# Moving weight copies, two expert loads and a transpose in a fused attention and expert kernel

## What was changed

Which pairs are copied ahead changes (two more of chunk 1, one fewer of chunks 2 and 3); 42 pieces stay 42. The eight pieces of the K stage are all issued after x tile 15; four of them stood after tile 11. The four pieces of the output projection move into V and Q. Weight tiles 40 to 47 share buffers 7 to 9, and the expert loads of experts 0 and 1, which go to SBUF that buffers 0 to 6 held, are issued in Q ahead of tile 40. Indices of padding rows in sorted tiles 8 to 17 and 20 to 22 are put out of bounds, so that the gather skips them. In the output projection transposes, logits, prefix and the choice of experts each come one output group or so earlier. Nothing that is stored changes.

```diff
--- before.py
+++ after.py
@@ -36,7 +36,7 @@
 RS = 16 * 416 * 2
 EARLY = [2, 5, 8, 11, 14, 17]
 LATE = [7, 15, 17, 18, 19, 20, 21, 22]
-CAST_FROM = [4, 6, 3, 3, 3]
+CAST_FROM = [4, 4, 4, 4, 3]
 CAST = [(c, e) for c in range(NC) for e in range(CAST_FROM[c], NE)]
 PIECES = [(c, e, h) for c, e in CAST for h in range(2)]
 NSTG = 4
@@ -47,6 +47,22 @@
 
 
 G_K, G_V, G_Q, G_O, G_E = 0, 64, 128, 160, 192
+
+
+def w_buf(seq):
+    return seq % NR if seq < 40 else 7 + (seq - 40) % 3
+
+
+def w_count(seq):
+    return sum(w_buf(i) == w_buf(seq) for i in range(seq + 1))
+
+
+def w_total(i):
+    return sum(w_buf(seq) == i for seq in range(48))
+
+
+def w_last(i, seq):
+    return max(k for k in range(seq) if w_buf(k) == i)
 
 
 def buf(e):
@@ -242,7 +258,7 @@
 
     def landed(self, c, e):
 
-        return 16 * (5 + (1 if e < 4 else 0) + c * (2 if e < len(EARLY) else 1))
+        return 16 * (w_total(buf(e)) + (1 if e < 4 else 0) + c * (2 if e < len(EARLY) else 1))
 
     def stage(self, n):
 
@@ -295,12 +311,12 @@
         def proj(G, seq, c):
 
             ps = self.ps[G % NB]
-            te.wait_ge(self.d_w[seq % NR], 16 * (seq // NR + 1))
+            te.wait_ge(self.d_w[w_buf(seq)], 16 * w_count(seq))
             self.bank_free(te, G)
             xh = self.xlnT[c // 2]
             lo = (c % 2) * CH
             for dc in range(ND):
-                mm = te.matmul(ps[:, :], self.wr[seq % NR][:, dc, :], xh[:, dc, lo:lo + CH],
+                mm = te.matmul(ps[:, :], self.wr[w_buf(seq)][:, dc, :], xh[:, dc, lo:lo + CH],
                                start=(dc == 0), stop=(dc == ND - 1))
             mm.then_inc(S("mm"), 1)
 
@@ -398,13 +414,12 @@
         for i in range(32):
             o_group(i)
             t = i // 4
-            if t >= 2 and i % 4 == 1:
-                prefix(t - 2)
+            if t >= 1 and i % 4 == 1:
+                transpose2(t - 1)
             if t >= 1 and i % 4 == 2:
-                transpose2(t - 1)
+                logits(t - 1)
             if t >= 1 and i % 4 == 3:
-                logits(t - 1)
-        prefix(6)
+                prefix(t - 1)
         transpose2(7)
         logits(7)
         prefix(7)
@@ -886,11 +901,11 @@
             v.drain()
             for q in range(4):
                 o_out(4 * t + q)
-                if q > 0:
-                    stats2(t, q - 1)
-                if q == 2 and t >= 2:
+                stats2(t, q)
+                if q == 0 and t >= 2:
                     place(t - 2)
-            stats2(t, 3)
+                if q == 2 and t >= 1:
+                    choose(t - 1)
             moments2(t)
             if t + 1 < NTO:
                 add_bias(t + 1)
@@ -901,8 +916,6 @@
                 v.tensor_scalar(out=self.xln2[t % 2][:, 1024:D], in0=self.x1[t % 4][:, 1024:D],
                                 scalar1=sm["rstd2"][:, t:t + 1], scalar2=sm["negm2"][:, t:t + 1],
                                 op0=ALU.mult, op1=ALU.add).then_inc(S("xln2b"), 1)
-            if t >= 1:
-                choose(t - 1)
         place(6)
         v.wait_ge(S("tr2"), 2 * NTO)
         v.wait_ge(S("lg"), NTO - 1)
@@ -972,7 +985,8 @@
         v.tensor_scalar(out=sm["wrap"][:, :], in0=sm["dst0"][:, :], scalar1=1024.0, scalar2=-1024.0,
                         op0=ALU.is_ge, op1=ALU.mult)
         v.drain()
-        v.tensor_add(out=sm["idx"][:, :], in0=sm["dst0"][:, :], in1=sm["wrap"][:, :]).then_inc(S("idx"), 1)
+        v.tensor_add(out=sm["idx"][:, 0:8], in0=sm["dst0"][:, 0:8], in1=sm["wrap"][:, 0:8]).then_inc(S("idx"), 1)
+        v.tensor_add(out=sm["idx"][:, 18:20], in0=sm["dst0"][:, 18:20], in1=sm["wrap"][:, 18:20])
         v.tensor_scalar(out=sm["cj"][:, :], in0=sm["ej"][:, :], scalar1=float(NE - 1), scalar2=None, op0=ALU.min)
         v.tensor_scalar(out=sm["inv"][:, :], in0=sm["map"][:, 0, :], scalar1=-16384.0, scalar2=16384.0,
                         op0=ALU.mult, op1=ALU.add)
@@ -983,6 +997,10 @@
                         op0=ALU.mult, op1=ALU.add)
         v.drain()
         v.tensor_add(out=sm["tab"][:, 0:NS], in0=sm["cj"][:, :], in1=sm["st"][:, :]).then_inc(S("tab"), 1)
+        v.tensor_add(out=sm["wrap"][:, :], in0=sm["wrap"][:, :], in1=sm["inv"][:, :])
+        v.drain()
+        for a, b in ((8, 18), (20, NS)):
+            v.tensor_add(out=sm["idx"][:, a:b], in0=sm["dst0"][:, a:b], in1=sm["wrap"][:, a:b])
         v.tensor_add(out=sm["dst"][:, :], in0=sm["dst0"][:, :], in1=sm["inv"][:, :]).then_inc(S("dst"), 1)
         v.tensor_tensor(out=sm["skip"][:, 0, :], in0=sm["se"][:, NE:2 * NE], in1=sm["early"][:, :], op=ALU.is_gt)
         v.tensor_tensor(out=sm["skip"][:, 1, :], in0=sm["se"][:, NE:2 * NE], in1=sm["early"][:, :], op=ALU.is_le)
@@ -1073,6 +1091,9 @@
                 return G_V + (seq - 16) * 4 + 4
             return G_Q + (seq - 32) * 2 + 2
 
+        def load0(e):
+            g.dma_start(out=self.wbuf(buf(e), 0), in_=self.e_w[0][NE - 1 - e]).then_inc(self.d_w[buf(e)], 16)
+
         left = list(PIECES)
 
         def piece():
@@ -1085,26 +1106,30 @@
             if seq < 3:
 
                 g.wait_ge(*self.x_read(seq + 1))
+            if seq == 40:
+                g.wait_ge(S("mm"), done_with(34))
+                load0(0)
+                g.wait_ge(S("mm"), done_with(36))
+                load0(1)
             if seq >= NR:
-                g.wait_ge(S("mm"), done_with(seq - NR))
+                g.wait_ge(S("mm"), done_with(w_last(w_buf(seq), seq)))
             if seq < 16:
                 src = self.w_k[KORD[seq]]
             elif seq < 32:
                 src = self.w_v[seq - 16]
             else:
                 src = self.w_q[KORD[seq - 32]]
-            g.dma_start(out=self.wr[seq % NR][:, :, :].rearrange("p a b -> p (a b)"),
-                        in_=src).then_inc(self.d_w[seq % NR], 16)
+            g.dma_start(out=self.wr[w_buf(seq)][:, :, :].rearrange("p a b -> p (a b)"),
+                        in_=src).then_inc(self.d_w[w_buf(seq)], 16)
             if seq == NR - 1:
                 g.dma_start(out=sm["gw"][:, :, :].rearrange("p a b -> p (a b)"),
                             in_=self.g_w).then_inc(self.d_cst, 16)
-                for t in (11, 15):
-                    g.wait_ge(*self.x_read(t))
-                    for _ in range(4):
-                        piece()
-            if 18 <= seq < 42:
+                g.wait_ge(*self.x_read(15))
+                for _ in range(8):
+                    piece()
+            if 18 <= seq < 44:
                 piece()
-            if seq in (18, 22, 26, 28, 30, 32):
+            if seq in (18, 20, 22, 24, 26, 28, 30, 32):
                 piece()
             if seq in (29, 33, 37, 41):
                 n = (seq - 29) // 4
@@ -1116,8 +1141,7 @@
 
         lim_w = g.to_reg(NE * 128 - 1)
 
-        def load0(e):
-            g.dma_start(out=self.wbuf(buf(e), 0), in_=self.e_w[0][NE - 1 - e]).then_inc(self.d_w[buf(e)], 16)
+        lim_t = g.to_reg(TO - 1)
 
         def load(c, e, late):
 
@@ -1136,10 +1160,9 @@
         g.wait_ge(S("qr"), 8)
         for i in range(4):
             g.wait_ge(self.d_xi[i], 16 * (1 + (i < 2)))
-        for e in range(4):
+        for e in range(2, 4):
             load0(e)
-        while left:
-            piece()
+        assert not left
         for i in range(4):
             g.wait_ge(self.d_x1[i], 64)
         for i in range(2):
@@ -1155,8 +1178,8 @@
 
         def gather(j):
             g.indirect_dma_start(out=self.xg[j][:, :], out_offset=None, in_=self.x2d,
-                                 in_offset=bass.IndirectOffsetOnAxis(ap=sm["idx"][:, j:j + 1], axis=0)
-                                 ).then_inc(self.d_xg[j], 16)
+                                 in_offset=bass.IndirectOffsetOnAxis(ap=sm["idx"][:, j:j + 1], axis=0),
+                                 bounds_check=lim_t, oob_is_err=False).then_inc(self.d_xg[j], 16)
 
         for j in range(8):
             gather(j)
```

## What the kernel has to compute

```python
def attn(X):                                  # X is layernorm(x), 4 x 2048 x 2048 fp32
    Q, K, V = jnp.split(X @ W_in.T + b_in, 3, axis=-1)
    Q, K = rope(Q, D // 2), rope(K, D // 2)
    A = jnp.sum(K / max(norm(K), 1e-12) * V, axis=-2)
    return (A[:, None, :] * Q) @ W_out.T + b_out + X

def ffn(x):                                   # x is layernorm of the layer before, 8 experts, top 2
    logits = x @ gate_w.T
    top_w, top_i = jax.lax.top_k(logits, 2)
    gates = scatter(softmax(top_w), top_i)
    return jnp.einsum('te,eto->to', gates, jnp.einsum('td,edo->eto', x, expert_w) + expert_b)

x = x + attn(layernorm(x))
x = x + ffn(layernorm(x))
```

## The kernel as it stood

| what | before |
|---|---|
| median of 3 | 1340.59 us (1340.57 to 1343.83) |
| the profiled execution | 1339.3 us, span of its slowest core (5) 1337.8 us |
| TensorE busy | 1125.5 us (84%) |
| queue of GpSimd, share of the 16 DMA engines | 66.3% |
| queue of SyncE | 17.9% |
| moved, mean | 244.54 MB, 183 GB/s |
| mean granted clock, core 5 | 0.930 |

### Its profile

The page is one execution under the profiler, slowest core; times in us unless marked ns, Lnnn a source line. Parts: engine busy times, 40 slices in busy tenths (PEclk is TensorE's granted clock), DMA queues, the critical chain, the costliest instruction groups (busy, mean ns, idle before and its releaser), DMA issues.

```text
span 1337.8 us, 17650 instructions; the slowest of 8 cores (1317.9 to 1337.8 us)
## 1 busy us (share of the span) xinstructions
PE 1125.5 (84%) x5963; PEld 550.2 (41%) x5963; DVE 399.2 (30%) x854; ACT 303.5 (23%) x360; POOL 260.3 (19%) x312
## 2 busy tenths in 40 slices
PE   1977799999999999999995393987899799697891
PEld 1433344444444444444442142644444344343450
DVE  4364322233844444530363166111000101001112
ACT  4454424352000000122331231322201211111120
POOL 2000010010010000100100001443242643524431
PEclk9988899999999999999998696988999799799896
DMA  9959996688999999990599935999989999899776
GB/s 231 239 142 167 173 146 98 116 117 157 121 139 120 135 130 143 126 165 1 195 184 138 237 144 186 305 198 195 181 194 217 300 248 250 274 229 276 259 220 220
DMA packets 59889, 244.54 MB, mean 183 GB/s; under 512 B 12077, under 2 KB 22512, under 8 KB 50976
## 3 DMA queue, kind: packets, MB, share of 16 engines
q0 software_dynamic: 33152, 157.93, 66.3%
q1 hardware_dynamic: 25504, 77.10, 17.9%
q10 hardware_dynamic: 1152, 8.39, 1.7%
HBM read 371.61 MB, written 80.22 MB: 338 GB/s over the span
## 4 chain that ended last, share of the span: by engine, by line
PE 52%; DMA 30%; another core or an unknown queue 5%; issue 4%; ACT 3%; DVE 2%; POOL 2%; DVEq 1%; POOLq 0%; SPq 0%; ACTq 0%
PE ps L303 38%; DMA yd<-stg,dst 15%; PE ps L351 5%; DMA xg<-x2d,idx 5%; PE ps L471 4%; DMA ring<-e_w,wid 3%; DMA xs<-x_all 3%; DMA tsin<-sinT 2%; PE ptr L471 1%; POOL yd L1169 1%; POOL ring L1131 1%; DMA bcol<-b_col 1%; PE ptr L434 1%; ACT stg L643 1%
## 5 line engine op out<-in xcount | busy, mean ns | idle before, releaser
L303 PE MATMUL ps<-xlnT,wr 128*128 128x512 bf16 x2560 | 564.7, 384 | 13.2 <-ACT xlnT L518 13.2
L303 PEld LDWEIGHTS ps<-xlnT,wr 128*128 128x128 bf16 x2560 | 252.3, 99 | 321.0 <-issue 28.3
L471 PE MATMUL ps<-ring,xg 128*128 x1264 | 247.4, 352 | 26.8 <-ACT stg L643 12.5
L471 PEld LDWEIGHTS ps<-ring,xg 128*128 128x128 bf16 x1264 | 123.4, 101 | 131.0 <-issue 53.5
L1169 POOL DMA_INDIRECT yd<-stg,dst x115 | 119.2, 1036 | 227.7 <-ACT stg L643 208.3
L351 PE MATMUL ps<-wo,yT 128*128 128x512 bf16 x512 | 115.9, 384 | 1.3 <-ACT yT L589 1.3
L1040 DVE TENSOR_TENSOR xc<-xc,y 128x832 f32<-128x832 f32 x16 | 16.5, 1033 | 318.7 <-DMA y<-yd 318.7
L471 PE MATMUL ptr<-ring,xg 128*128 x384 | 75.3, 352 | 11.8 <-DMA ring<-e_w,wid 11.8
L643 ACT ACTIVATE stg<-ps,gs 128x416 f32<-128x416 f32 (+1 forms) x79 | 45.9, 601 | 169.6 <-DMA yd<-stg,dst 143.8
L764 DVE SCALAR_TENSOR_TENSOR pb<-ps,bcol,kT 128x512 bf16<-128x512 f32 x64 | 47.9, 750 | 110.6 <-PE ps L303 110.6
L351 PEld LDWEIGHTS ps<-wo,yT 128*128 128x128 bf16 x512 | 49.5, 99 | 59.2 <-issue 4.5
(11 more groups left out here) (175 smaller groups left out, 735.3 us busy)
## 6 DMA issues: line engine op xcount, KB each, us to landing
e_wb<-e_w POOLq DMA_DIRECT2D x32, 832.0 KB, 19.8
xs<-x_all SPq DMA_DIRECT2D x16, 1024.0 KB, 16.1
y<-yd SPq DMA_DIRECT2D x32, 416.0 KB
wr<-w_k POOLq DMA_DIRECT2D x16, 512.0 KB, 14.4
wr<-w_v POOLq DMA_DIRECT2D x16, 512.0 KB, 7.9
wo<-w_o POOLq DMA_DIRECT2D x4, 2048.0 KB, 48.9
wr<-w_q POOLq DMA_DIRECT2D x16, 512.0 KB, 37.8
x<-x_all SPq DMA_DIRECT2D x8, 1024.0 KB, 9.9
```

Source lines behind the costliest of these rows:

```text
L303: mm = te.matmul(ps[:, :], self.wr[seq % NR][:, dc, :], xh[:, dc, lo:lo + CH], start=(dc == 0), stop=(dc == ND - 1))
L471: te.matmul(ps[:, 0:W], self.xg[j][:, dc * 128:(dc + 1) * 128], self.ring[:, bass.ds(v - self.RB, W * 2)].bitcast(BF16), start=(dc == 0), ...
```

## A guess before measuring

The prediction took three differently bound stretches: first transposes waiting for x tiles, Q's second half with idle engines, and the output projection waiting behind full DMA engines. -15 + 27 - 42 + 3 - 7 = -34 us gave 1306 us, range 1284 to 1328.

## On the chip

Run time went down by 1.2%.

| | kernel before | changed kernel |
|---|---|---|
| median | 1340.58 us | 1329.33 us |
| ratio, with its 95% interval | 1 | 0.9883 (0.9846 to 0.992) |
| profiled execution, span of its slowest core | 1337.8 us (core 5) | 1325.4 us (core 7) |
| moved | 244.54 MB | 241.86 MB |

The kernel became 1.2% faster, against a forecast of 1306 us.

A forecast was written before the change was run, and what follows sets the result against it.

The forecast's parts named there:

- Start, forecast -15 us: First transposes, 110 to 150 us: pieces moved behind x tile 15 take back most of TensorE's 17.8 us idle, -15 us.
- Q, forecast +27 us: Second half of Q: added loads and pieces nearly fill idle engines; weights issued only three tiles ahead stall TensorE, +27 us.
- The three buffers: Q tiles from 40: weights issued only three tiles (21 us) ahead, queued behind other transfers, give stalls of about 27 us.
- the strongest way to a slower kernel: Q tiles from 40 on all starve, about 90 us in place of 27, time 1365 us; chance of slower 0.07.
- Output projection, forecast -42 + 3 us: Output projection: 38.4 us of waits and about 4 us of lower clock taken back; earlier transposes cost 3 us.
- Gather, forecast -7 us: Expert stage: 896 of 2,944 gathered rows fall away, 3.7 MB; 7 of 27.8 us of waits taken back.

## Review

### Why the direction was right and the size wrong

The forecast was 1306 us, from a sum of -34 us; 1329.33 us were measured, ratio 0.9883 (0.9846 to 0.992). **The main cause: the 16 DMA engines, and not TensorE, set the end of Q once the idle 46 us there are filled.** With the changed kernel they are full from 125 to 646 us, TensorE waits 44 us for Q weights, and Q ends 33 us later, which takes back most of the 38 us won in the output projection. Without eight copies issued at 188 to 257 us, some 300 us before the stall, the kernel took 1299.2 us, ratio 0.9751 (0.9728 to 0.9774) to the kernel before, with 20 us of waits for Q weights. Beside it ran a kernel with these copies, alike up to the end of Q, that also gathers the padding rows: 38 us of waits and 1317.98 us.

- **Start, forecast -15 us: right in kind and size there, but not kept.** TensorE's idle time from 110 to 150 us fell from 17.8 to 4.3 us, and the long run of K matmuls starts 15 to 22 us earlier on the 8 cores, 18 in the median. With this part alone in the kernel before, Q ended only 4.5 us earlier, a wait of 10 us for a Q weight appeared, and the one execution took 1336.31 us beside 1341.97 us. A gain at the start was added to the sum as if TensorE bounded everything behind it.
- **Q, forecast +27 us: this is the step that failed.** From the end of K's first part to the end of Q the loss was 51 us, core for core (47 to 55; Q ends 33 us later although K's long run starts 18 us earlier): 44 us of waits and a rest of about 6 us (3 to 9), the size of what the lower clock after the waits cost. On core 5, from 560 to 646 us, 167 matmul records took 42.1 us where 403 took 85.9 us at full clock, which is an estimate of 6 us more for the 167. The forecast set the 6.6 MB that come into Q, 45 us, against the 46 us of idle engines, and took only the delays of single weights as cost. It left out two things that also eat the idle time: the four pieces that leave the x tiles (3.3 MB, about 25 us at 130 GB/s) go after 125 us, and TensorE arrives earlier, 20 us on core 5. An estimate from that core's rows: 45 to 51 us for what comes into Q, 25 for the shifted pieces and 20 for the early start are 90 to 96 us, against an idle time of about 78 us in the kernel before (0.22 of 120 us, 0.07 of 100, 0.91 of 20 and all of 26). That overdraws it by 12 to 18 us before any weight is late. The other half of the stall is local, as the forecast had it: 20 us of waits were left without the eight copies, when the engines had slack (0.80) just before them.
- **The three buffers, given as the cause of the stalls and of the strongest way to a slower kernel: wrong.** With the two loads back in the projection the waits were 25 us with three buffers and 27 us with ten, and the times 1324.36 and 1323.07 us; with ten, Q weights issued earlier landed 75 to 97 us after their issue. What three buffers cost while the loads are in Q is not shown, as the loads take the memory of the others. That way's price did not add up either: 90 us in place of 27 make 1370 us and not 1365, and eight tiles at 15 us are 120 us.
- **Output projection, forecast -42 + 3 us: right.** It took 122.5 us instead of 160.5, and the wait for the normalised tile fell from 38.4 to 7.9 us. The earlier transposes wait in 2 to 4 places, up to 4.5 us, and cost nothing beyond that forecast. But this gain and the loss in Q are one account: putting two loads back moved 17 us from Q into the projection, putting four pieces back took 21 us out of Q and put 25 us into it, and the last matmul of the projection stayed between 796.5 and 804 us in all of them.
- **Gather, forecast -7 us: not seen in the time.** With all rows gathered the waits for them rose from 15 to 23 us and the ratio was 0.988 (0.9855 to 0.9905) against 0.9883, which leaves room for about 6 us either way. The rows skipped were 2.7 MB by the bytes moved, not the 3.7 MB of the forecast. The expert stage as a whole went from 459.5 to 454 us, which is within what it differs between kernels that are alike in it.

What would have shown it: the DMA engines' share was 0.97 to 1.02 at 110 to 180 us and again from 400 to 600 us in the kernel before. Copies put in and around such stretches found no free time here: they pushed what stood behind them up to the next idle stretch. The Trainium skill, page "DMA: Bandwidth & Descriptors", section "Issuing engines are not separate DMA queues", says that transfers started by any engine end up on the same 16 DMA engines and interleave. The trace agrees: the tiles of x on SyncE's queue and the pieces on GpSimd's shared them at 110 to 150 us, and with the pieces gone the share fell from 1.02 to 0.44 at 110 to 125 us.

What stays open: how much of the local 20 us is due to the loads, the pieces and the 2 MB output weight each (no run took two of them away together); whether the engines are full by their own rate or because the memory answers slowly, which the share of their time does not tell; and how much faster than 1299.2 us the split between copies ahead and fp32 loads can be made.

### What to carry to other kernels

Where DMA engines are full for long, keep one account of their work from one idle stretch to the next: the idle share of all slices, less the copies that are moved in, less what the compute engine will be early. A transfer taken out of one stage and an earlier start of another are paid at the same next deadline, and removing bytes (here eight copies of 0.83 MB) brought more than three ways of placing transfers did (ratio 0.9751 against 0.9834 and 0.9862, and one execution at 1315.88 us beside 1341.97), even at the price of larger loads later. More buffers did not help behind full engines: 27 us of waits with ten, 25 with three.

### What the runs showed of the hardware that was not expected

- The engines' share and their GB/s are different things: fully busy, they moved 109 to 159 GB/s in the changed kernel's stretches of fp32 to bf16 copies and weight casts, and 253 GB/s at a share of 0.79 in the projection. The share tells what room there is, the GB/s what the room is worth.
- TensorE's waits cost a second time in its clock. In the changed kernel the granted clock was 0.51, nearly the lower of its two levels, 1.2 GHz instead of 2.4, from 580 to 600 us, where it had worked 4.7 of 20 us, and 0.74 from 620 to 646 us. The loss up to the end of Q was 51 us with 44 us of waits; by the estimate above the lower clock is about 6 us of the difference.
